# A language-model layer with a mixture of experts: when expert weights 2 to 7 are asked for, and how the last 64 hidden features are multiplied

**Trace summary.** One profiled execution on the slowest core, in us unless ns is written; L12 is line 12 of the kernel. 1 busy time (PEld: TensorE's weight loads), 2 busy tenths in 40 slices (PEclk: granted clock), 3 DMA queues, 4 the chain that ended last, 5 costly groups with the idle time before them and its releaser, 6 DMA issues. The chain is left out here.

```text
span 1021.0 us, 23845 instructions
## 1 busy us (share of the span) xinstructions
PE 842.8 (83%) x9133; PEld 602.7 (59%) x9133; DVE 652.6 (64%) x1011; ACT 536.0 (53%) x1167; POOL 590.6 (58%) x568
## 2 busy tenths in 40 slices
PE   1366786898998998998998898875359999999994
PEld 1124464665666665666666576654337777777773
DVE  5464767788888878878877977656733333333332
ACT  2204565676767667666676666784323333333331
POOL 7113746588778769769778768682024444433331
PEclk9667898999999999999999999997569999999998
DMA  4324334345544444444345435323993222222221
GB/s 151 94 70 130 106 101 125 105 129 159 149 122 141 123 136 131 125 143 140 114 131 150 128 108 149 99 78 141 331 423 77 42 42 42 42 42 41 43 37 21
DMA packets 82924, 119.08 MB, mean 117 GB/s; under 512 B 7840, under 2 KB 66336, under 8 KB 81664
## 3 DMA queue, kind: packets, MB, share of 16 engines
q1 hardware_dynamic: 74560, 105.22, 33.5%
q0 software_dynamic: 8256, 12.33, 6.8%
HBM read 73.29 MB, written 44.17 MB: 115 GB/s over the span
## 5 line engine op out<-in xcount | busy, mean ns | idle before, releaser
L374 POOL TENSOR_TENSOR probs<-p,probs 128x512 f16<-128x512 f32 (+3 forms) x384 | 392.1, 1043 | 159.6 <-ACT probs L425 156.6
L424 ACT ACTIVATE p<-st 128x512 f32<-128x512 f32 (+3 forms) x384 | 191.6, 499 | 110.4 <-PE st L564 62.3
L705 DVE TENSOR_REDUCE mx<-pair 128x2 f32<-128x1024 f32 (+1 forms) x192 | 180.4, 953 | 98.4 <-PE pair L545 88.2
L425 ACT ACTIVATE probs<-st 128x512 f16<-128x512 f32 (+3 forms) x384 | 193.4, 504 | 0.0
L562 PE MATMUL st<-stack 128*128 128x512 f16 (+3 forms) x384 | 129.5, 337 | 29.0 <-ACT probs L425 27.8
L964 POOL DMA_INDIRECT out<-work,slot_token x39 | 61.6, 1579 | 155.0 <-DVE work L1263 155.0
L1111 PE MATMUL bank<-w_experts,x_halves 128*128 x936 | 148.6, 316 | 0.6 <-issue 0.6
L542 PE MATMUL pair<-stack 128*128 128x512 f16 (+3 forms) x384 | 105.3, 338 | 44.5 <-DVE h L728 12.6
L582 PE MATMUL ctx<-v,probs 128*128 128x65 f16 x3456 | 133.4, 195 | 0.2 <-POOL probs L374 0.2
L582 PEld LDWEIGHTS ctx<-v,probs 128*128 128x128 f16 x3456 | 122.8, 98 | 15.9 <-issue 1.1
L564 PE MATMUL st<-aug 65*128 65x512 f16 (+3 forms) x384 | 129.9, 338 | 0.0
(11 more groups left out here) (148 smaller groups left out, 1285.2 us busy)
## 6 DMA issues: line engine op xcount, KB each, us to landing
part<-wexp SPq DMA_DIRECT2D x64, 272.0 KB, 3.4
w_split<-part SPq DMA_DIRECT2D x64, 272.0 KB, 2.6
w_experts<-w_split SPq DMA_DIRECT2D x8, 2176.0 KB, 18.3
qk_rows<-high SPq DMA_DIRECT2D x32, 256.0 KB, 2.8
qk_rows<-low SPq DMA_DIRECT2D x32, 256.0 KB, 2.5
stack<-qk_rows SPq DMA_DIRECT2D x32, 256.0 KB, 3.6
stack<-qk_rows SPq DMA_DIRECT2D x64, 128.0 KB, 3.5
aug<-qk_rows SPq DMA_DIRECT2D x32, 256.0 KB, 4.5
```

The source lines that it names most:

```text
L374: nc.gpsimd.tensor_tensor(p16[1][:, s // NPC, c:c + w], p32[:, s % RING, 0:w], p16[0][:, s // NPC, c:c + w], ALU.subtract).then_inc(plo_do ...
L424: nc.scalar.activation(p32[:, s % RING, 0:w], st_ps[s % 2][:, 0:w], ACT.Exp)
L425: nc.scalar.activation(p16[0][:, s // NPC, c:c + w], st_ps[s % 2][:, 0:w], ACT.Exp).then_inc(st_free, 1)
L705: nc.vector.reduce_max(mx[:, :, hf].rearrange("p (h q) -> p h q", h=2)[:, :, qt], pair_ps[PAIR["max", n, i] % 2][:, :, 0:w], AX.X).then_in ...
```

**Timings so far.**

- time, median of 3 runs: 1021.58 us (1018.7 to 1022.2)
- the profiled execution's own time: 1022.69 us
- its span: 1021.0 us
- PE busy / VectorE / ScalarE / GpSimd: 842.8 / 652.6 / 536.0 / 590.6 us
- gate and up matmuls (L1111), 936: 148.6 us busy
- down matmuls (L1130), 702: 83.0 us busy, 273 ns mean
- expert stage, from 705 us; its first gather issued: 742.68 us
- DMA engines from 744 to 753 us: busy throughout, 421 GB/s; PE clock 0.50
- steady tiles, 766 to 1003 us: PE busy 237.0 of 237.0 us, PE clock 1.00, DMA share 0.26

**Computes.**

```python
def _moe(hidden_states, router_w, gate_w, up_w, down_w):
    x = hidden_states.reshape(-1, Hd)
    logits = x @ router_w.T
    probs = jax.nn.softmax(logits.astype(jnp.float32), axis=-1)
    top_w, top_idx = jax.lax.top_k(probs, TOP_K)
    onehot = jax.nn.one_hot(top_idx, E, dtype=x.dtype)
    w_te = jnp.einsum('tk,tke->te', top_w, onehot)
    g = jnp.einsum('th,eih->tei', x, gate_w)
    u = jnp.einsum('th,eih->tei', x, up_w)
    h = jax.nn.silu(g) * u
    y = jnp.einsum('tei,ehi,te->th', h, down_w, w_te)

h = take(W, x)
h = h + attn(layernorm(h), wqkv, wo)
h = h + _moe(layernorm(h), router_w, gate_w, up_w, down_w)
```

**Patch.** The loads of experts 2 to 7 now wait, on the queue's engine, until each of the first four gathers has landed. In the sixth chunk the lower 64 rows of the transposed hidden tile hold the high halves of the last 64 features, and the upper 64 rows their low halves: VectorE writes the last 64 features a second time behind the first (in place of the zeros), and after the transpose subtracts the high half from the upper 64 rows. The weights of the chunk hold the last 64 features twice. So one matmul of 128 rows gives high by high and low by high, and one of 64 rows gives high by low: 17 down matmuls a tile.

```diff
--- before.py
+++ after.py
@@ -34,6 +34,7 @@
 
 
 UP_COL, DOWN_COL = KC * FF, 2 * KC * FF
+REST = FF - (FC - 1) * P
 WCOLS = DOWN_COL + FC * DM
 PARTS = 8
 PART = WCOLS // PARTS
@@ -878,7 +879,6 @@
         lowered_ready, expd_ready = sm("lowered_ready"), sm("expd_ready")
         expert_ready, token_hots, tokens_ready = sm("expert_ready"), sm("token_hots"), sm("tokens_ready")
         slots_ready, gate_hots, gates_ready = sm("slots_ready"), sm("gate_hots"), sm("gates_ready")
-        pad_zero = sm("pad_zero")
         x_loaded = [sm(f"x_loaded{r}") for r in range(XR)]
         y_stored = [sm("y_stored0"), sm("y_stored1")]
         xt_tp, x_ready = sm("xt_tp"), sm("x_ready")
@@ -916,6 +916,9 @@
             load_expert(1)
             sp.dma_start(out[0:T, :].rearrange("(t p) d -> p t d", p=P), h[:]).then_inc(out_ready, 16)
             sp.dma_start(out[T:T + P, :], zeros16[:, :].bitcast(F32)).then_inc(out_ready, 16)
+
+            for r in range(XR):
+                sp.wait_ge(x_loaded[r], 16)
             for e in range(2, E):
                 load_expert(e)
             for e in range(E):
@@ -1124,20 +1127,25 @@
                 pe.wait_ge(ht_lo, j + 1)
                 if j > 0:
                     pe.wait_ge(y_scaled, j)
-                for c in range(FC):
+                for c in range(FC - 1):
                     lo = DOWN_COL + c * DM
                     for a, d in ((0, 0), (0, 1), (1, 0)):
-                        mm = nc.tensor.matmul(y_ps[:, 0:DM], hT[:, a, c * P:(c + 1) * P],
-                                              w[:, bass.ds(e, 1), d, lo:lo + DM].rearrange("p o d -> p (o d)"),
-                                              start=(c == 0 and a == 0 and d == 0), stop=(c == FC - 1 and a == 1))
-                mm.then_inc(y_ready, 1)
+                        nc.tensor.matmul(y_ps[:, 0:DM], hT[:, a, c * P:(c + 1) * P],
+                                         w[:, bass.ds(e, 1), d, lo:lo + DM].rearrange("p o d -> p (o d)"),
+                                         start=(c == 0 and a == 0 and d == 0), stop=False)
+
+                lo = DOWN_COL + (FC - 1) * DM
+                nc.tensor.matmul(y_ps[:, 0:DM], hT[0:REST, 0, (FC - 1) * P:FC * P],
+                                 w[0:REST, bass.ds(e, 1), 1, lo:lo + DM].rearrange("p o d -> p (o d)"), start=False, stop=False)
+                nc.tensor.matmul(y_ps[:, 0:DM], hT[:, 0, (FC - 1) * P:FC * P],
+                                 w[:, bass.ds(e, 1), 0, lo:lo + DM].rearrange("p o d -> p (o d)"),
+                                 start=False, stop=True).then_inc(y_ready, 1)
 
             x_transpose(0)
             x_transpose(1)
             pe.wait_ge(expert_ready, 1)
             gate_up(0)
             slot_gates()
-            pe.wait_ge(pad_zero, 1)
             for j in range(1, NJ):
                 hidden_transpose(j - 1)
                 if j + 1 < NJ:
@@ -1240,20 +1248,25 @@
                 for k in range(TOPK):
                     last = nc.vector.tensor_tensor(col_gate[:, a, k], col_hot[:, k], per_choice(part[:, k, :]), ALU.mult)
                 last.then_inc(gate_hots, 1)
-            nc.vector.memset(hh[:, FF:FC * P], 0.0).then_inc(pad_zero, 1)
 
             def gated(j):
                 dve.wait_ge(sg_ready, j + 1)
                 dve.wait_ge(u_ready, j + 1)
                 for c in range(2):
-                    last = nc.vector.scalar_tensor_tensor(hh[:, c * FH:(c + 1) * FH], u_ps[c][:, 0:FH], 1.0 / W_SCALE,
-                                                          sg[:, c * FH:(c + 1) * FH], ALU.mult, ALU.mult)
+                    nc.vector.scalar_tensor_tensor(hh[:, c * FH:(c + 1) * FH], u_ps[c][:, 0:FH], 1.0 / W_SCALE,
+                                                   sg[:, c * FH:(c + 1) * FH], ALU.mult, ALU.mult)
+
+                last = nc.vector.scalar_tensor_tensor(hh[:, FF:FC * P], u_ps[1][:, FH - REST:FH], 1.0 / W_SCALE,
+                                                      sg[:, FF - REST:FF], ALU.mult, ALU.mult)
                 last.then_inc(hh_ready, 1)
 
             def hidden_low(j):
-                for c, (lo, hi) in enumerate(ht_cols):
-                    dve.wait_ge(ht_hi, 2 * j + c + 1)
-                    last = nc.vector.tensor_tensor(hT[:, 1, lo:hi], ht_ps[c][:, 0:hi - lo], hT[:, 0, lo:hi], ALU.subtract)
+                dve.wait_ge(ht_hi, 2 * j + 1)
+                nc.vector.tensor_tensor(hT[:, 1, 0:4 * P], ht_ps[0][:, :], hT[:, 0, 0:4 * P], ALU.subtract)
+                dve.wait_ge(ht_hi, 2 * j + 2)
+                nc.vector.tensor_tensor(hT[:, 1, 4 * P:5 * P], ht_ps[1][:, 0:P], hT[:, 0, 4 * P:5 * P], ALU.subtract)
+                last = nc.vector.tensor_tensor(hT[REST:P, 0, 5 * P:6 * P], ht_ps[1][REST:P, P:2 * P],
+                                               hT[REST:P, 0, 5 * P:6 * P], ALU.subtract)
                 last.then_inc(ht_lo, 1)
 
             def y_scale(j):
@@ -1302,8 +1315,8 @@
     def up_layout(w):
         return np.asarray(w).transpose(0, 2, 1).reshape(E, KC, P, FF).transpose(0, 2, 1, 3).reshape(E, P, KC * FF)
 
-    down = np.pad(np.asarray(L0_ffn_down_w).transpose(0, 2, 1), ((0, 0), (0, FC * P - FF), (0, 0)))
-    down = down.reshape(E, FC, P, DM).transpose(0, 2, 1, 3).reshape(E, P, FC * DM)
+    down = np.asarray(L0_ffn_down_w).transpose(0, 2, 1)
+    down = np.concatenate([down, down[:, FF - REST:]], 1).reshape(E, FC, P, DM).transpose(0, 2, 1, 3).reshape(E, P, FC * DM)
 
     arrays = {
         "ids": np.asarray(x).reshape(NT, P).T,
```

**Predicted.** TensorE was taken to set the time, waiting for something else only at the start, for the first two gathers. Sum: -4.5 - 4.3 + 0.3 + 0.7 = -7.8 us, from 1021.6 to 1013.8 us, between 1010.5 and 1019.5.

**Outcome.** Run time went up by 1.1%.

The changed kernel takes 1032.44 us, median of 4 runs (1029.08 to 1035.0), against 1021.79 us before. The ratio is 1.0109 with a 95% interval of 1.0072 to 1.0146: slower by 11 us. The attention part is unchanged code, and its end differs by up to 4 us between executions (the first gather is issued at 739.4 to 743.4 us in the eight profiles of this study). So the time of the expert stage from the first gather's issue to the end of the span is compared too: 1021.0 - 742.68 = 278.3 us before, 1029.5 - 741.86 = 287.6 us after, 9.3 us more.

The account below looks back on a forecast made before the run.

Parts of the forecast that it names:

- One matmul less saves 0.109 us a tile: Expert-stage tile: one down matmul fewer than eighteen, at 0.109 us each, saves 4.3 us over 39 tiles.
- strongest other side: Each tile: the 64-row matmul empties TensorE's pipeline twice, at most 0.33 us, 12.8 in all, giving 1026 us; slower: 0.08.
- The gathers land early: Expert-stage start: with later weights held back, gathers land in 2.8 us and the first transposes start at about 745.6.
- So the first gate and up matmuls start at 748: Expert-stage start: first gate and up matmuls at about 748.2 instead of 753.21, removing about 4.5 us.
- Given back later, 0.7 us: First tiles: scatters and gathers run beside the weights and scatters follow one another, a stall of about 0.7 us in all.
- The loads start 11 us later and do no harm in themselves: Weights of experts 2 to 7 start some 11 us later, all there by about 780; expert 2 is needed much later.
- VectorE's added operations are hidden: Each tile: two added VectorE operations, about 0.2 us each, are hidden; after the last tile they show for 0.3 us.

**Why the prediction was wrong.**

The forecast was 7.8 us faster, and the kernel became 11 us slower (ratio 1.0109, 1.0072 to 1.0146). The main cause is that both halves of the change cost time: a matmul on 64 rows put gaps of 0.21 us a tile into TensorE's stream, more than the 0.109 us of the matmul that was saved, and the loads, issued behind the gathers, held back a count at the start and then a gather, for which TensorE waited 2.15 us. Measured from the first gather's issue to the end, in one profile each, the 17 down matmuls alone cost 4.1 us (ratio 1.0039, 1.0013 to 1.0064), the later loads alone 3.1 us (ratio 1.0021, 0.9995 to 1.0047: the times alone don't show a loss, the trace shows the waits). Both together cost 9.3 us. Of the 2.2 us by which that is above the sum, 1.7 is one set of gate and up matmuls at a lower clock (5.43 us against 3.75) behind a wait of nearly the same length; how many executions have it isn't known.

**One matmul less saves 0.109 us a tile: wrong, this step changed the sign of its term.** The count went from 18 to 17, but the matmul on 64 rows and the 128-row matmul after it each took 0.21 us, twice the pace of 0.109 of the others. So a tile went from 6.42 to 6.52 us, which is 39 x 0.10 = 3.9 us, where -4.3 was forecast. With the loads where they were before and all 128 rows in that matmul, both took 0.11 us, a tile took 6.31 us and the kernel 1018.2 us (ratio to the kernel before 0.9972, 0.9948 to 0.9996), against 1027.17 us with 64 rows. So it is the number of rows and not the rest of the tile's change. The forecast named this danger as its strongest other side, with up to 0.33 us a tile, and gave all of slower a chance of 0.08. The kind of cost was right and the size about two thirds of that bound: 2 x 0.105 = 0.21 us. (By its own terms that side came to 1013.8 + 12.8 = 1026.6 us, where it wrote 1026.) The trace before couldn't give the size: its matmul of 65 rows shows no such cost. It starts 0.22 us after one of 128 rows with the same 512 columns, and the next starts 0.22 us after it:

```profile
403.72 0.38 PE L562 MATMUL st<-stack 128*128 128x512 f16 x1
403.94 0.38 PE L564 MATMUL st<-aug 65*128 65x512 f16 x1
404.16 0.22 PE L567 MATMUL st<-mask_k,identb 128*128 128x128 bf16 x1
```

The Trainium skill, TensorEngine Tiling (Array Packing), section Key Properties, says: "Changing tiling mode (not just tile) drains the TensorE". This case agrees as far as it goes: there is a gap in front of the matmul on 64 rows and one behind it. Only the gaps are shown, not that they are a drain, and the mark 64*128 in the profile doesn't show it either, as the 65-row matmul without gaps is marked 65*128. The Trainium skill, TensorE: Matmul & The Clock Gate, section Why this matters for your kernels, says that a single matmul of 32 rows takes as long as one of 128. The matmul of 64 rows here agrees: 279 ns for the matmul itself, beside 273.

**The gathers land early: right.** TensorE got the first, issued at 741.86, after 2.8 us, where it had been 7.0, and the transposes began at 744.65 and 746.01 us (745.6 and 746.9 were forecast, for a first gather issued at 742.68).

**So the first gate and up matmuls start at 748: wrong, and this step lost all of the start's gain.** They started at 752.55, 10.7 us after the first gather's issue, where it had been 10.5. They wait for a count of loaded experts, which the load queue's engine raises behind its loads in the order of its program. The change put four waits ahead of the six loads, and their issue takes 3.17 us, so the count of expert 0, whose weights had been there for at least 10 us, came at about 752.5. That could have been read from the source; the forecast has a term for when the data arrive, and none for the count. With the later loads, 18 down matmuls, and experts 0 and 1 counted ahead of the waits, the matmuls started 5.4 us after the first gather's issue, so the 5.5 us of the forecast was right for the gathers alone. (From 753.21 to the 748.2 that it named is 5.0 us; its sum had 4.5.)

**Given back later, 0.7 us: right in kind, mis-sized.** It was 4.7 us in the profile of the kernel after, and 2.9 with the later loads alone. With the loads beside them, a scatter took 12.7 us and the gather behind it 13.1, where the quiet ones take 3.8 and 2.8. The forecast gave no working for its 0.7 us. The first gathers before took up to 8.9 us beside the same loads, with no scatter ahead of them, and at that the sixth gather would have been in time: it is issued 11 us before TensorE needs it. At 13.1 us it was late, TensorE waited 2.15 us, and the clock fell. With the later loads, 18 down matmuls and the gathers issued one tile earlier no tile waited, and the stage took 277.9 us instead of 281.4 (0.7 of that by the clock of the first tile).

**The loads start 11 us later and do no harm in themselves: right for the weights, wrong for what runs beside them.** They were issued 18.4 us later (at 749.18, where it was 730.82) and were in at about 782.5 (780 was forecast). No tile waited for expert 2 or a later one. But there are 31 us of full engines wherever the loads are put. Before, they lay under the routing and the first two tiles, to about 768. The first five gathers were the only indirect transfers that met them, and that cost 5.1 us: the first gate and up matmuls came 10.5 us after the first gather's issue, and 5.4 with quiet engines and the early count. After, scatters and gathers of the running tiles met them. With 18 down matmuls, the later loads and the early count the start was 5.2 us better than with the later loads alone and the stage took 281.4 us, the same as without: two tiles waited for gathers. With the earlier gathers besides it took 279.1 us, where 278.3 was the kernel before: the first two scatters took 12.0 and 11.8 us, each is issued only when the one before it has landed, and so the second held up VectorE for 7.16 us and, through it, TensorE. In both kernels with the early count what was won at the start was lost again in a later wait. By the whole kernel's time none of the four runs with the later loads and 18 down matmuls differs clearly from the kernel before (ratios 0.9986 to 1.0021, each interval holds 1).

**VectorE's added operations are hidden: right.** In a steady tile its last product ends at 842.64, and the weights of the transposes are loaded at 843.24. At the very end TensorE waits 2.0 us for the low halves, where it was 1.8, so 0.2 us shows and 0.3 was forecast.

How the packets meet, worked out from the rows of DMA queues of the kernel after from 763 to 777 us (packets, MB, share of 16 engines):

```profile
q1 hardware_dynamic: 362, 5.74, 96.7%
q0 software_dynamic: 91, 0.09, 4.1%
```

From this a packet of the loads holds an engine for 0.967 x 16 x 14 / 362 = 0.60 us, one of a gather or scatter for 0.041 x 16 x 14 / 91 = 0.10 us. If a long packet goes between each two short ones, the 12.7 us of a scatter would be some 18 turns of 0.7 us. That is an estimate from these rows, and not shown: no run here changed the size of the packets. It fits what the Trainium skill, DMA: Bandwidth & Descriptors, section Queues, rings and completion order, states: an engine goes round the queues that have work, a whole packet at a time.

**What to carry to other kernels.**

Don't trade a full-row matmul for one of 64 rows in a stream of 128-row ones: it cost more than it saved, while all 128 rows, with what they add made useful or harmless, kept the saving. When a wait is put into a queue's program, read what stands behind it, counts and signals too, and not only the transfers. And when a bulk transfer is moved, ask which small transfers will now run beside it: here a scatter took three times as long (12.7 us instead of 3.8) and a gather behind it nearly five times (13.1 instead of 2.8), so they have to be issued that much earlier, and scatters that wait for one another add up.

**What the runs showed of the hardware that was not expected.**

- A matmul on 64 rows between such on 128 rows has a gap on either side: 0.21 us instead of 0.11, twice. One of 65 rows has none, in the same kernel and in the one before.
- An indirect scatter beside loads that fill the engines (414 to 430 GB/s) took 11.8 to 12.7 us instead of 3.8, and a gather behind it 10.0 to 13.1 instead of 2.8.
- Behind a wait of about 2 us the granted clock of TensorE fell to 0.50 in three cases (2.15, 2.04 and 1.62 us, then 0.55 of issue each) and stayed at 1.00 in one (1.92 us, then 0.59). So the length of the wait alone doesn't tell which it will be. Where it fell, the 24 matmuls behind it took 5.43 us instead of 3.58 to 3.75: such a wait can cost nearly its own length again.
